# Two expert layers around an attention layer on one core: zero pads, weight splitting, table semaphore and down weights rearranged

## The chip, the core and the metric

The kernel runs on one core of a Trainium2 chip. Its engines are PE (TensorE, matrix products; PEld is its weight loading), ACT (ScalarE), DVE (VectorE), POOL (GpSimd) and SP (SyncE, which here issues most of the DMAs). Each has its own queue of instructions, taken in order; semaphores order them between the engines. The metric is the device time of one execution in microseconds (us); less is better.

## The reference

A batch of 16 sequences of 1024 tokens with 256 values goes through an expert layer, attention, and the same expert layer again, each added to its input.

```python
x = x + 0.5 * ffn(layernorm(x))
x = x + attn(layernorm(x))
x = x + 0.5 * ffn(layernorm(x))

def ffn(x):     # 8 experts, 2 for each token, no token dropped
    w, i = top_k(x @ router_w + router_b, 2);  w = softmax(w)
    # tokens sorted by expert, then by ragged products:
    y = (silu(xs @ we_gate[e]) * (xs @ we_up[e])) @ we_down[e]
    # each y times its w, added back at its token

def attn(x):    # 16 heads of 16
    lat = (x @ W_k + x @ W_v) @ W_down_kv
    k, v, q = lat @ W_up_k, lat @ W_up_v, x @ W_q
    s = (q k^T / 16) * exp(-0.01 |t - t'|)
    return softmax(s) @ v @ W_o
```

## The kernel before

**Expert layer (class `Moe`, tags m1 and m2).** Tokens are routed into regions of a DRAM buffer `xs`, one for each expert (and, in the second layer, for each of four parts of the tokens, cut at groups 15, 25 and 30 of 32). Behind a region's last row 128 rows of zeros are written (`pad`, L326 to L332), so that the blocks of 128 rows that follow read nothing stale. A table on the chip holds for every block its expert and its place. A block goes through a loop that every engine writes out in its own order (`tensor` L335, `scalar` L418, `vector` L463), j counting the blocks:

- TensorE: the gate-up product of block j (L396, six matmuls of 512 columns), the transposes of h of block j-1 (L404), the transposes of x of block j+2 (L385), the down product of block j-2 (L413, six matmuls of 256 columns).
- ScalarE: silu of j (L446), the rounded copy of x of j+2 (L437), the copy of y of j-2 out of PSUM (L456).
- VectorE: silu times up of j (L611), the rounded copy of h of j-1 (L618) and its rest (L620), the rest of x of j+2 (L588), and the adds that combine finished outputs (L599, L602) where the schedule has some.
- SP: the load of a block (L286), the store of its y (L305).

Products of fp32 values are made from a rounded high part and the rest: high times high, high times rest, rest times high (`HALVES`). So weights too lie in the chip as two tiles, `wgu[0]`, `wgu[1]` and `wdn[0]`, `wdn[1]`; 24 shares of them are loaded by SP (L324), rounded by ScalarE (L460) and their rest taken by VectorE (L635). Gate and up weights of an expert are columns side by side; the high part and the rest of the down weights lie in two tiles.

In the second layer GpSimd gathers each token's two y rows back (L699) while later blocks run, for 15 groups of 512 tokens in the first stretch, 10 in the second, 5 in the third and 2 at the end; each group has two add steps in VectorE's loop, in two blocks that follow each other.

**Attention (class `Attention`).** `order` writes a plan of items; every engine walks it and does its own part of each item. At the start SP loads the tables of the gathered rows (`load_tables`) and the tokens (`load_tokens`), with one semaphore `x_in` for both, and then constants. GpSimd gathers the first layer's y rows (L1622) once all three loads have landed. VectorE sets constants, adds the gathered rows (L1418), normalizes (L1440 to L1427), and multiplies the projections by the decay (L1560). In the long middle TensorE's scores and weighted sums of 128 pairs of heads run in 8 steps a pair (1038 steps in all), and the finished tokens are normalized again, routed (`r_` items) and scattered into `xs` for the second layer. `last_order` (L932) orders the last batch's output and routing; from its first item on, one share of the second layer's weights goes behind each item (`share`, `share_in`), and behind the last share come the zero pads of the first 24 regions (`pads`). Then `Moe.sync` waits for the table (L583 writes it) and loads the first eight blocks (L286).

Of the kernel before, what the change touches and what calls it, by code (L numbers as in the profile page):

```python
# [19 lines left out]
E = 8  # L20
# [92 lines left out]
class Moe:  # L113
# [3 lines left out]
    def __init__(self, nc, sig, NT, xin, out, xs, ys, cst, w, begin, tag, tables=None, routes=None):  # L117
# [17 lines left out]
        self.wdn = [sb(f"wdn{i}", [128, 2, E * D], F32R) for i in range(2)]  # L135
# [48 lines left out]
        self.pad_rows, self.tabled = sig.new("m_pad_rows", 2 if self.routed else 1), sig.new("m_tabled", 1)  # L184
# [6 lines left out]
        self.y_done, self.y_taken = (sig.new("m_" + n, NB) for n in ("y_done", "y_taken"))  # L191
# [9 lines left out]
        for x in range(E):  # L201
            for h in range(2):
                self.shares.append((w["gu"[h]][x], [t[:].rearrange("p k (e h n) -> p k e h n", e=E, h=2)[:, :, x, h, :] for t in self.wgu]))
            self.shares.append((w["d"][x], [t[:].rearrange("p k (e n) -> p k e n", e=E)[:, :, x, :] for t in self.wdn]))
# [38 lines left out]
    def sync(self, e, w):  # L243
# [56 lines left out]
        if self.routed:  # L300
            self.pad(e, w, range(self.NR - E, self.NR), 2)
# [33 lines left out]
    def tensor(self, e, w, bank):  # L335
# [53 lines left out]
        for j in range(NB + 2):  # L389
            if j < NB:  # L390
                expert[j] = e.value_load(self.tabE[0:1, j:j + 1], min_val=0, max_val=E - 1)
                gu = bank[2 + j % 2]
                w.wait_ge(*self.xg_lo.at(j + 1))
                w.wait_ge(*self.h_done.at(j - 1))
                for k, (p, q) in enumerate(HALVES):
                    ins = e.matmul(gu, self.xgT[:, j % 3, p, 128 * (k // 3):128 * (k // 3) + 128],  # L396
                                   self.wgu[q][:, k // 3, bass.ds(expert[j] * 512, 512)], start=(k == 0), stop=(k == 5))
                ins.then_inc(self.gu_done.sem, 1)
            if 1 <= j < NB + 1:
                i = j - 1  # L400
                w.wait_ge(*self.h_done.at(i + 1))
                w.wait_ge(*self.h_split.at(i - 1))
                for k in range(2):
                    ins = e.transpose(bank[4 + i % 2][:, 128 * k:128 * k + 128], self.hb[:, i % 2, 128 * k:128 * k + 128], self.ident[:])  # L404
                ins.then_inc(self.h_turned.sem, 1)
            if j + 2 < NB:
                turn_x(j + 2)
            if j >= 2:
                i = j - 2
                w.wait_ge(*self.h_split.at(i + 1))  # L410
                w.wait_ge(*self.y_taken.at(i - 1))
                for k, (p, q) in enumerate(HALVES):
                    ins = e.matmul(bank[6 + i % 2][:, 0:D], self.hT[:, i % 2, p, 128 * (k // 3):128 * (k // 3) + 128],  # L413
                                   self.wdn[q][:, k // 3, bass.ds(expert[i] * D, D)], start=(k == 0), stop=(k == 5))
                ins.then_inc(self.y_done.sem, 1)


    def scalar(self, e, w, bank):  # L418
# [23 lines left out]
        for j in range(NB + 2):  # L442
            if j < NB:
                w.wait_ge(*self.gu_done.at(j + 1))
                w.wait_ge(*self.h_done.at(j - 1))
                e.activation(self.sg[:, j % 2], bank[2 + j % 2][:, 0:256], ACT.Silu).then_inc(self.silu.sem, 1)  # L446
            if j == 4:
# [4 lines left out]
            if j >= 2:  # L452
# [3 lines left out]
                e.activation(self.yb[:, i % self.NYB], bank[6 + i % 2][:, 0:D], ACT.Copy).then_inc(self.y_taken.sem, 1)  # L456
# [6 lines left out]
    def vector(self, e, w, bank, own):  # L463
# [143 lines left out]
        for j in range(NB + 2):  # L607
# [96 lines left out]
class Attention:  # L704
# [4 lines left out]
    def __init__(self, nc, sig, x0, ys, tables, x1, x2, parts, mdram, xs, routes, cst, w, begin):  # L709
# [31 lines left out]

        self.RX, self.rxT = sb("RX", [128, 2, 2, D]), sb("rxT", [128, 2, 256])
# [17 lines left out]
        self.loaded, self.x_in = sig.new("a_loaded", 16 * 17), sig.new("a_x_in", 48 * B)  # L760
        self.y_in, self.x1_out = sig.new("a_y_in", 256 * B - 128), sig.new("a_x1_out", 16 * B)
        self.y_first = sig.new("a_y_first", 128)
# [20 lines left out]
    def order(self):  # L783
# [4 lines left out]
        begun, late, outs, route, after, split = {0}, [], [], [], [], None  # L788
# [21 lines left out]
        for s in range(-8 - LEAD, 8 * NPAIR + 2):  # L810
# [33 lines left out]
            yield from routing()  # L844
            for _ in range(2 if s < 48 else 1):
# [7 lines left out]
            if 0 < s <= 8 * NPAIR:  # L853
                wp, wk = divmod(s - 1, 8)
                yield ("W", wp, wk)
                if wk == 7:
                    late.append((wp, self.norm_order(wp)))
        yield ("next",)
        shares = iter([("share_in", 0), ("share_in", 1), ("share_in", 2)] + [
            item for i in range(24) for item in ((("share_in", i + 3),) if i < 21 else ()) + (("share", i), None)] + [("pads",), None])  # L860
# [8 lines left out]
        for item in self.last_order():  # L869
            yield item  # L870
            yield from share()
# [60 lines left out]
    def last_order(self):  # L932
# [5 lines left out]
        yield from (("res", b, 0), ("res", b, 1), ("oturn", b, 0, 0), ("oturn", b, 0, 1), ("out", b, 0), ("store", b, 0), ("res", b, 2), ("out", b, 1), ("store", b, 1), ("res", b, 3), ("oturn", b, 1, 0), ("oturn", b, 1, 1))  # L938
        yield from do(0, "r_stats", "r_newton", "r_center")
# [120 lines left out]
    def sync(self, e, w):  # L1060
# [15 lines left out]
        for kind, *at in self.plan:  # L1076
# [52 lines left out]
            if kind == "pads":  # L1129
                self.following.pad(e, w, range(self.routes.NR - E), 1)  # L1130
# [16 lines left out]
    def load_tables(self, e, b):  # L1147
        e.dma_start(self.yib[:], self.tables[0][:, 8 * b:8 * b + 8, :]).then_inc(self.x_in.sem, 16)
        e.dma_start(self.gab[:], self.tables[1][:, 8 * b:8 * b + 8, :]).then_inc(self.x_in.sem, 16)
# [243 lines left out]
    def vector(self, e, w, ps, bank, own):  # L1393
        XR, ve, mv = self.XR, self.ve, self.mv
        fence(w, self.begin)
        e.memset(self.kst[96:99, :, :, :], 1.0).then_inc(self.ones_set.sem, 1)
        e.memset(self.V[:, :, :, :, 16:17], 1.0).then_inc(self.v_ones.sem, 1)
        e.memset(bank[4], 0.0).then_inc(self.v_zero.sem, 1)
        w.wait_ge(*self.loaded.at(272))
        first, fin, base, NR = self.routes.first, self.routes.fin, self.base, self.routes.NR  # L1400
        e.tensor_copy(self.tri[:], self.trif[:])
        e.memset(self.ones[:], 1.0).then_inc(self.r_consts.sem, 1)
        k = own.end(e.tensor_scalar_mul(first[:], self.misc[:, 0:NR], float(self.routes.CAP)))
        w.wait_ge(*k)
        based = own.end(e.tensor_copy(base[:, 0, :], first[:, 0:E]))
        e.tensor_tensor(self.wk[:], self.wk[:], self.wv, ALU.add).then_inc(self.w_ready.sem, 1)
        e.tensor_scalar_mul(self.wq[:], self.wq[:], 1.0 / 16.0).then_inc(self.w_ready.sem, 1)
        last, z = None, 0
        for kind, *at in self.plan:
            if kind == "add" and not at[0]:  # L1410
                _b, half, k = at
                rows = (self.rows2 if half else self.rows).rearrange("p (t k) d -> p t k d", k=2)
                w.wait_ge(*self.x_in.at(48))
# [78 lines left out]
            if kind == "pads":  # L1492
                w.wait_ge(*based)
                w.wait_ge(*self.following.loaded.at(48))
                self.following.pad_at(e, w, own, slice(0, self.routes.NR - E))
# [111 lines left out]
    def gpsimd(self, e, w, own):  # L1607
# [3 lines left out]
        for kind, *at in self.plan:  # L1611
            if kind == "gather":
                b, half, t = at
                rows = self.rows if b or not half else self.rows2
                w.wait_ge(*self.x_in.at(48 * (b + 1)))
# [8 lines left out]
            if kind == "add" and at[0]:  # L1624
                b, half, k = at
                w.wait_ge(*self.y_in.at(128 * (2 * b + half)))
# [180 lines left out]
```

## Time and profile before

| | |
|---|---|
| median of 3 runs | 5844.03 us (5838.21 to 5853.16) |
| the profiled execution | 5847.86 us, of which the span 5846.0 |
| first expert layer's blocks | from 360 to 1036 us |
| attention, long middle | from 1160 to 4970 us |
| second expert layer's blocks | from 5045 to 5806 us |
| TensorE busy | 5331.6 us (91% of the span) |
| VectorE busy | 4635.0 us (79%) |
| ScalarE busy | 3293.6 us (56%) |
| GpSimd busy | 2830.1 us (48%) |

The profile is of one execution. Its times count from the span's start; L12 is line 12 of the kernel. A row of the timeline merges like instructions that follow each other (x6); a bracket gives the engine's idle time before it and what ended it. Matmuls are pipelined, so a row's length is more than the time by which it moves the next one; the spacing of starts is the better measure.

### The profile page before, as it was taken

What the parts mean: (1) busy time and instruction counts of PE and PEld (TensorE: products, weight loads), DVE (VectorE), ACT (ScalarE), POOL (GpSimd) and SP (SyncE); (2) the same over time, 40 slices, a digit from 0 to 9 for tenths busy, and PEclk for the clock granted to TensorE, in tenths of its full rate; (3) what the DMA queues carried; (4) which work ended last, traced back from release to release, by engine and by line L of the source; (5) the groups of instructions that cost most, each with busy time, mean ns of one, the idle gap of its engine ahead of it and who ended that gap; (6) DMA issues with size and microseconds to landing.
All of it is one profiled execution on the core that took longest, in us unless ns stands there. A gap on an engine that the chain in (4) does not pass through costs nothing.

```text
span 5846.0 us, 114802 instructions
## 1 busy us (share of the span) xinstructions
PE 5331.6 (91%) x35920; PEld 3207.8 (55%) x35920; DVE 4635.0 (79%) x14385; ACT 3293.6 (56%) x6565; POOL 2830.1 (48%) x2873
## 2 busy tenths in 40 slices
PE   5559999389999999999999999999999999699997
PEld 5548888134444444444444444444444444588886
DVE  7735555478989899889888988888888997556776
ACT  1124444246676666666766667666666766344443
POOL 6740000354757647566576575664756423300455
PEclk9999999689999999999999999999999999799998
DMA  5533333544555545555455555554555543434777
GB/s 173 172 110 105 105 105 103 140 96 89 131 108 124 124 101 131 110 117 135 103 123 121 108 128 109 115 126 100 129 109 112 116 81 63 153 105 123 234 244 228
DMA packets 538668, 731.97 MB, mean 125 GB/s; under 512 B 80313, under 2 KB 454369, under 8 KB 538081
## 3 DMA queue, kind: packets, MB, share of 16 engines
q1 hardware_dynamic: 488928, 590.35, 41.9%
q0 software_dynamic: 49152, 134.28, 7.6%
q8 instruction: 309, 5.06, 0.4%
q14 instruction: 279, 2.28, 0.1%
HBM read 426.83 MB, written 297.53 MB: 124 GB/s over the span
## 4 chain that ended last, share of the span: by engine, by line
PE 72%; POOL 11%; DVE 8%; issue 4%; ACT 1%; DMA 1%; SPq 1%; POOLq 0%; DVEq 0%; ACTq 0%
PE psum L1320 14%; PE psum L1165 13%; PE psum L396 13%; PE psum L1174 10%; PE psum L413 6%; POOL xs L658 4%; DVE at_mx L1462 4%; PE psum L1178 3%; POOL at_xT L1622 2%; PE psum L385 2%; PE psum L404 2%; PE psum L1223 2%; PE psum L1296 2%; POOL at_Sd L1700 1%; ACT at_P L1385 1%
## 5 line engine op out<-in xcount | busy, mean ns | idle before, releaser
L1385 ACT ACTIVATE at_P<-psum 128x512 f32<-128x512 f32 x4096 | 2123.9, 602 | 1020.7 <-PE psum L1174 540.7
L1462 DVE TENSOR_REDUCE at_mx<-psum 128x4 f32<-128x512 f32 x3584 | 2218.9, 681 | 179.9 <-PE psum L1165 174.2
L1165 PE MATMUL psum<-at_kst,at_qst 96*128 96x128 bf16 (+3 forms) x7168 | 1597.0, 293 | 69.4 <-DVE at_mx L1462 46.0
L1174 PE MATMUL psum<-at_qst,at_kst 99*128 99x512 bf16 (+3 forms) x5120 | 1462.1, 318 | 41.6 <-ACT at_P L1385 41.6
L1165 PEld LDWEIGHTS psum<-at_kst,at_qst 96*128 96x128 bf16 x7168 | 618.1, 98 | 1326.6 <-DVE at_mx L1462 547.7
L1320 PE MATMUL psum<-at_P,at_V 128*17 128x512 f32 x8192 | 1092.7, 605 | 0.0
L1700 POOL TENSOR_TENSOR at_Sd<-at_Sd,at_m 128x1024 f32<-128x1024 f32 x256 | 484.2, 1897 | 844.8 <-DVE at_m L1471 840.9
L1174 PEld LDWEIGHTS psum<-at_qst,at_kst 99*128 99x128 bf16 x5120 | 491.1, 98 | 181.4 <-ACT at_P L1385 66.6
L1178 PE MATMUL psum<-at_ident,at_Sd 128*128 128x128 f32 x2048 | 565.3, 276 | 0.0
L1457 DVE CUSTOM_DVE_ANT_0 at_Sd<-psum,at_Dm 128x128 f32<-128x128 f32 x2048 | 442.5, 286 | 86.2 <-PE psum L1165 85.8
L699 POOL DMA_INDIRECT m2Y<-ys,m2yi x256 | 245.6, 960 | 512.1 <-ACT m2X L456 433.1
L396 PE MATMUL psum<-m2wgu,m2xgT 128*128 x1728 | 456.0, 399 | 7.0 <-issue 4.7
L396 PE MATMUL psum<-m1wgu,m1xgT 128*128 x1584 | 414.1, 396 | 0.5 <-issue 0.5
L1660 POOL TENSOR_TENSOR at_pt<-at_qs,at_pt 128x1024 bf16<-128x1024 f32 x120 | 256.0, 2133 | 224.7 <-ACT at_pt L1357 223.2
L396 PEld LDWEIGHTS psum<-m2wgu,m2xgT 128*128 128x128 f32 x1728 | 306.4, 189 | 68.2 <-issue 16.5
L1357 ACT ACTIVATE at_pt<-at_qs 128x1024 bf16<-128x1024 f32 x256 | 273.9, 1071 | 114.5 <-POOL at_qs L1660 44.1
L1622 POOL DMA_INDIRECT at_xT<-ys,at_yib x248 | 245.0, 988 | 190.7 <-PE psum L1223 119.3
L1660 POOL TENSOR_TENSOR at_qs<-at_qs,at_pt 128x1024 f32<-128x1024 f32 x120 | 256.5, 2137 | 140.1 <-ACT at_pt L1357 138.4
L1610 POOL MEMSET at_half<- 128x8 f32 x1 | 0.1, 105 | 666.2 <-issue 666.2
L1178 PEld LDWEIGHTS psum<-at_ident,at_Sd 128*128 128x128 f32 x2048 | 290.3, 142 | 56.0 <-issue 0.3
L611 DVE TENSOR_TENSOR m1X<-m1X,psum 128x256 f32<-128x256 f32 x264 | 111.3, 421 | 263.3 <-ACT m1X L446 263.3
L396 PEld LDWEIGHTS psum<-m1wgu,m1xgT 128*128 128x128 f32 x1584 | 279.1, 188 | 49.1 <-issue 1.2
(267 smaller groups left out, 7957.1 us busy)
## 6 DMA issues: line engine op xcount, KB each, us to landing
parts<-at_pt SPq DMA_DIRECT2D x768, 128.0 KB
at_qst<-parts SPq DMA_DIRECT2D x768, 128.0 KB
at_kst<-parts SPq DMA_DIRECT2D x128, 384.0 KB
m2X<-xs SPq DMA_DIRECT2D x288, 128.0 KB, 2.2
ys<-m2X SPq DMA_DIRECT2D x288, 128.0 KB, 1.8
m1X<-xs SPq DMA_DIRECT2D x264, 128.0 KB, 2.1
ys<-m1X SPq DMA_DIRECT2D x264, 128.0 KB, 1.7
at_kst<-parts SPq DMA_DIRECT2D x128, 256.0 KB
```

Of the source, the lines that this page charges most:

```text
L396: ins = e.matmul(gu, self.xgT[:, j % 3, p, 128 * (k // 3):128 * (k // 3) + 128], self.wgu[q][:, k // 3, bass.ds(expert[j] * 512, 512)], st ...
L413: ins = e.matmul(bank[6 + i % 2][:, 0:D], self.hT[:, i % 2, p, 128 * (k // 3):128 * (k // 3) + 128], self.wdn[q][:, k // 3, bass.ds(expert ...
L1165: ins = e.matmul(bank[z % 4][:, col - 512 * u:col - 512 * u + ln], self.qst[0:96, s, side, 128 * t:128 * t + 128], self.kst[0:96, s, 1 - s ...
L1174: ins = e.matmul(turns[a % 3][:, q0 - 512 * qh:q0 - 512 * qh + ln], self.kst[0:99, s, side, 128 * kb:128 * kb + 128], self.qst[0:99, s, 1 ...
L1178: ins = e.transpose(turns[a % 3][:, 128 * (kb % 4):128 * (kb % 4) + 128], self.Sd[:, (2 * p + hh) % 4, kb, :], self.ident[:])
L1320: ins = e.matmul(V[c:c + 17, :], self.V[:, b % 2, kb, 2 * (p % 8) + hh, :], self.P[:, self.p_slot(p, kb, hh) % NP, 512 * qh:512 * qh + 512 ...
L1385: e.activation(self.P[:, i % NP, 512 * qh:512 * qh + 512], turns[a % 3], ACT.Exp).then_inc(self.taken.sem, 1)
L1457: ins = e.tensor_tensor_reduce(self.Sd[:, (2 * p + hh) % 4, 4 * u + t, :], of[:, t], self.Dm[:], 1.0, LOWEST, ALU.mult, ALU.max, accum_out ...
L1462: e.tensor_reduce(self.mx[:, p % 2, hh, 8 * o + 4 * u:8 * o + 4 * u + 4], of, op=ALU.max, axis=AX.X).then_inc(self.s_read.sem, 1)
L1622: e.indirect_dma_start(rows[:, 2 * t + k, :], None, self.ys, bass.IndirectOffsetOnAxis(ap=self.yib[:, 4 * half + t, k:k + 1], axis=0)).the ...
L1660: e.tensor_tensor(pt[:, j % 2, 2] if c else self.qs[:, i % 2], self.qs[:, i % 2], pt[:, j % 2, c], ALU.subtract).then_inc(self.part_lo.sem, 1)
L1700: e.tensor_tensor(sd, sd, self.m[:, p % 2, 8 * hh:8 * hh + 8].rearrange("p (t o) -> p t o", o=1).to_broadcast([128, 8, 128]), ALU.subtract ...
```

## The change

Five things change. The down weights lie in one tile, high part and rest side by side, so that the high part of h meets both in one matmul of 512 columns, and the rest of h the high part in one of 256: four matmuls instead of six. Their two halves of 256 columns in PSUM are added behind: ScalarE copies the first, VectorE adds the second. ScalarE makes the rounded copy of h that VectorE made. The zero pads of the first 24 regions are written inside attention, eight after each of the first three parts is routed, one to a step, from a zero tile and an index tile of attention's own. The weight shares of the second layer begin behind the sixth item of `last_order` (their first three loads before it), and a few items there change places. The tables have a semaphore `t_in` of their own, for which the gathers wait; the adds wait for `x_in` as well. VectorE's constants at attention's start move behind the first half's adds, and the memset of the ones rows of `kst` behind the centring.

```diff
-        self.wdn = [sb(f"wdn{i}", [128, 2, E * D], F32R) for i in range(2)]
+        self.wdn = sb("wdn", [128, 2, E * 2 * D], F32R)
...
-                for k, (p, q) in enumerate(HALVES):
-                    ins = e.matmul(bank[6 + i % 2][:, 0:D], self.hT[:, i % 2, p, 128 * (k // 3):128 * (k // 3) + 128],
-                                   self.wdn[q][:, k // 3, bass.ds(expert[i] * D, D)], start=(k == 0), stop=(k == 5))
+                for k in range(2):
+                    for p, n in ((0, 2 * D), (1, D)):
+                        ins = e.matmul(bank[6 + i % 2][:, 0:n], self.hT[:, i % 2, p, 128 * k:128 * k + 128],
+                                       self.wdn[:, k, bass.ds(expert[i] * 2 * D, n)], start=(k == 0 and p == 0), stop=(k == 1 and p == 1))
...
@@ Moe.scalar, behind silu @@
+            if 1 <= j < NB + 1:
+                i = j - 1
+                w.wait_ge(*self.h_turned.at(i + 1))
+                w.wait_ge(*self.y_done.at(i - 1))
+                e.activation(self.hT[:, i % 2, 0], bank[4 + i % 2][:, 0:256], ACT.Copy).then_inc(self.h_hi.sem, 1)
...
-                e.activation(self.yb[:, i % self.NYB], bank[6 + i % 2][:, 0:D], ACT.Copy).then_inc(self.y_taken.sem, 1)
+                e.activation(self.yb[:, i % self.NYB], bank[6 + i % 2][:, 0:D], ACT.Copy).then_inc(self.y_copied.sem, 1)
...
@@ Moe.vector @@
-                w.wait_ge(*self.h_turned.at(i + 1))
+                w.wait_ge(*self.h_hi.at(i + 1))
-                k = own.end(e.tensor_copy(self.hT[:, i % 2, 0], bank[4 + i % 2][:, 0:256]))
-                w.wait_ge(*k)
...
             if j + 2 < NB:
                 split_x(j + 2)
+            if j >= 2:
+                i = j - 2
+                w.wait_ge(*self.y_copied.at(i + 1))
+                e.tensor_tensor(self.yb[:, i % self.NYB], bank[6 + i % 2][:, D:2 * D], self.yb[:, i % self.NYB], ALU.add).then_inc(self.y_taken.sem, 1)
             combine(j)
...
+                    if item[0] == "r_rank" and 4 * item[1] + item[2] + 1 in [2 * c for c in self.routes.cuts[1:-1]]:
+                        part = self.routes.cuts.index((4 * item[1] + item[2] + 1) // 2) - 1
+                        yield ("padrows", part)
+                        pads.extend(range(E * part, E * part + E))
...
             yield from routing()
+            if pads:
+                yield ("pad", pads.pop(0))
...
-        for item in self.last_order():
+        for n, item in enumerate(self.last_order()):
             yield item
-            yield from share()
+            if n >= 5:
+                yield from share()
...
@@ Attention.sync @@
-            if kind == "pads":
-                self.following.pad(e, w, range(self.routes.NR - E), 1)
+            if kind == "pad":
+                x = at[0]
+                w.wait_ge(*self.pad_set.at(1))
+                w.wait_ge(*self.pad_rows.at(x // E + 1))
+                r = e.value_load(self.padi[0:1, x:x + 1], min_val=0, max_val=self.routes.NR * self.routes.CAP - 128)
+                e.dma_start(self.xs[bass.ds(r, 128), :], self.pzero[:]).then_inc(self.following.padded.sem, 16)
...
@@ Attention.vector @@
-        e.memset(self.kst[96:99, :, :, :], 1.0).then_inc(self.ones_set.sem, 1)
...
+            if kind == "latent" and not at[0]:
+                e.memset(self.kst[96:99, :, :, :], 1.0).then_inc(self.ones_set.sem, 1)
+                e.memset(self.pzero[:], 0.0).then_inc(self.pad_set.sem, 1)
             if kind == "add" and not at[0]:
                 _b, half, k = at
+                if half and not k:
+                    w.wait_ge(*self.loaded.at(272))
+                    e.tensor_tensor(self.wk[:], self.wk[:], self.wv, ALU.add).then_inc(self.w_ready.sem, 1)
...
-                w.wait_ge(*self.x_in.at(48))
+                w.wait_ge(*self.x_in.at(16))
+                w.wait_ge(*self.t_in.at(32))
...
@@ Attention.gpsimd, gather @@
-                w.wait_ge(*self.x_in.at(48 * (b + 1)))
+                w.wait_ge(*self.t_in.at(32 * (b + 1)))
```

## Rows read from the trace of the kernel before

**Rows 1.** Stages: stretch, length, busy (instructions) of PE, PEld, DVE, ACT, POOL, clock, DMA share, GB/s.

```profile
360.00:1036.00 676.00, 673.11 (x4217) 586.94 (x4217) 401.47 (x1060) 307.89 (x794) 13.64 (x16) 1.00 0.33 104
...
1160.00:4970.00 3810.00, 3667.30 (x25854) 1768.70 (x25858) 3366.10 (x10351) 2550.50 (x4719) 2220.67 (x2173) 0.98 0.51 112
```

**Rows 2.** Timeline of one block, first layer: start us, us, engine, line, operation, out<-in, count, idle.

```profile
802.31 0.38 PE L404 MATMUL psum<-m1ident,m1X 128*128 128x128 f32 x2
...
802.53 0.38 PE L385 MATMUL psum<-m1ident,m1X 128*128 128x128 f32 x2
...
802.67 0.95 PE L413 MATMUL psum<-m1wdn,m1hT 128*128 x6
802.93 0.42 DVE L611 TENSOR_TENSOR m1X<-m1X,psum 128x256 f32<-128x256 f32 x1 [0.99 <-ACT m1X L446]
...
803.27 0.42 DVE L618 CAST m1hT<-psum 128x256 fp32r<-128x256 f32 x1
...
803.46 1.56 PE L396 MATMUL psum<-m1wgu,m1xgT 128*128 x6
803.65 0.39 ACT L456 ACTIVATE m1X<-psum 128x256 f32<-128x256 f32 x1 [0.32 <-PE psum L413]
...
804.86 0.38 PE L404 MATMUL psum<-m1ident,m1X 128*128 128x128 f32 x2
```

**Rows 3.** Stages, for the gate-up matmuls of L396 alone: busy of PE and PEld.

```profile
5080.00:5395.00 315.00, 192.68 (x744) 131.63 (x744) 1.00 0.35 108
5395.00:5764.00 369.00, 217.92 (x823) 144.90 (x823) 1.00 0.78 242
```

**Rows 4.** Timeline of blocks in the second layer while a group is combined.

```profile
5406.32 1.56 PE L396 MATMUL psum<-m2wgu,m2xgT 128*128 x6
...
5406.75 0.42 DVE L618 CAST m2hT<-psum 128x256 fp32r<-128x256 f32 x1
...
5407.20 0.42 DVE L620 TENSOR_TENSOR m2hT<-psum,m2hT 128x256 fp32r<-128x256 f32 x1
...
5409.05 1.65 PE L396 MATMUL psum<-m2wgu,m2xgT 128*128 x6
...
5410.36 0.42 DVE L620 TENSOR_TENSOR m2hT<-psum,m2hT 128x256 fp32r<-128x256 f32 x1
...
5412.08 1.65 PE L396 MATMUL psum<-m2wgu,m2xgT 128*128 x6 [0.19 <-issue]
...
5414.72 1.55 PE L396 MATMUL psum<-m2wgu,m2xgT 128*128 x6
```

**Rows 5.** Timeline of attention's start, VectorE and GpSimd.

```profile
1043.54 10.30 DVE L1396 MEMSET at_kst<- 3x12288 bf16 x1 [7.69 <-issue]
...
1047.26 1.08 POOL L1622 DMA_INDIRECT at_xT<-ys,at_yib  x1 [5.99 <-DMA at_XR<-in_L_attn_x]
...
1078.44 2.67 DVE L1427 TENSOR_SCALAR at_XR<-at_XR,at_mv,at_rs 128x256 f32<-128x256 f32 x8 [2.94 <-POOL at_rs L1648]
...
1089.51 1.29 DVE L1560 TENSOR_TENSOR at_qs<-psum,at_decay 128x512 f32<-128x512 f32 x2 [8.40 <-PE psum L1223]
```

**Rows 6.** The chain that ended last, at both seams: start us, us, what.

```profile
1040.58 5.88 DMA at_XR<-in_L_attn_x
...
5038.19 1.87 DMA xs<-m2zero
```

**Rows 7.** Timeline of the seam into the second layer.

```profile
4975.71 0.63 ACT L460 ACTIVATE m2wgu<-m2wst 128x512 fp32r<-128x512 f32 x1 [4.22 <-DMA m2wst<-in_L_ffn_we_gate]
...
4991.05 0.58 ACT L1376 ACTIVATE at_OF<-psum 128x512 f32<-128x512 f32 x1
...
5011.91 26.61 SPq L332 DMA_DIRECT2D xs<-m2zero  x24
...
5035.14 0.47 DVE L583 TENSOR_SCALAR m2tabR<-m2tabI 1x288 int32<-1x288 int32 x1
...
5041.00 8.31 SPq L286 DMA_DIRECT2D m2X<-xs  x8
```

More of the change, by code:

```diff
@@ L183, in __init__ @@
         self.w_hi, self.w_lo = sig.new("m_w_hi", 24), sig.new("m_w_lo", 24)
-        self.pad_rows, self.tabled = sig.new("m_pad_rows", 2 if self.routed else 1), sig.new("m_tabled", 1)
+        self.pad_rows, self.tabled = sig.new("m_pad_rows", 1), sig.new("m_tabled", 1)
         self.bounded, self.tables_full = sig.new("m_bounded", 1), sig.new("m_tables_full", 1)
@@ L190, in __init__ @@
         self.h_turned, self.h_split = (sig.new("m_" + n, NB) for n in ("h_turned", "h_split"))
-        self.y_done, self.y_taken = (sig.new("m_" + n, NB) for n in ("y_done", "y_taken"))
+        self.y_done, self.y_copied, self.y_taken = (sig.new("m_" + n, NB) for n in ("y_done", "y_copied", "y_taken"))
+        self.h_hi = sig.new("m_h_hi", NB)
         self.events = {} if tables else self.schedule()
@@ L203, in __init__ @@
                 self.shares.append((w["gu"[h]][x], [t[:].rearrange("p k (e h n) -> p k e h n", e=E, h=2)[:, :, x, h, :] for t in self.wgu]))
-            self.shares.append((w["d"][x], [t[:].rearrange("p k (e n) -> p k e n", e=E)[:, :, x, :] for t in self.wdn]))
+            self.shares.append((w["d"][x], [self.wdn[:].rearrange("p k (e q n) -> p k e q n", e=E, q=2)[:, :, x, q, :] for q in range(2)]))
     def route_memory(self, sb):
@@ L300, in sync @@
         if self.routed:
-            self.pad(e, w, range(self.NR - E, self.NR), 2)
+            self.pad(e, w, range(self.NR - E, self.NR), 1)
         for j in range(NB + 2):
@@ L787, in order @@
         gather, units = [(b, self.gather_order(b)) for b in range(1, B)], [(b, self.unit_order(b)) for b in range(1, B)]
-        begun, late, outs, route, after, split = {0}, [], [], [], [], None
+        begun, late, outs, route, after, split, pads = {0}, [], [], [], [], None, []
         def advance(queue):
@@ L857, in order @@
                     late.append((wp, self.norm_order(wp)))
+        yield from (("pad", r) for r in pads)
         yield ("next",)
-        shares = iter([("share_in", 0), ("share_in", 1), ("share_in", 2)] + [
-            item for i in range(24) for item in ((("share_in", i + 3),) if i < 21 else ()) + (("share", i), None)] + [("pads",), None])
+        yield from (("share_in", 0), ("share_in", 1), ("share_in", 2))
+        shares = iter([
+            item for i in range(24) for item in ((("share_in", i + 3),) if i < 21 else ()) + (("share", i), None)])
         def share():
@@ L937, in do @@
             return ((kind, b, t2) for kind in kinds)
-        yield from (("res", b, 0), ("res", b, 1), ("oturn", b, 0, 0), ("oturn", b, 0, 1), ("out", b, 0), ("store", b, 0), ("res", b, 2), ("out", b, 1), ("store", b, 1), ("res", b, 3), ("oturn", b, 1, 0), ("oturn", b, 1, 1))
-        yield from do(0, "r_stats", "r_newton", "r_center")
+        yield from (("res", b, 0), ("res", b, 1), ("oturn", b, 0, 0), ("oturn", b, 0, 1), ("out", b, 0), ("store", b, 0), ("res", b, 2), ("out", b, 1), ("store", b, 1))
+        yield from do(0, "r_stats", "r_newton")
+        yield from (("res", b, 3), ("oturn", b, 1, 0), ("oturn", b, 1, 1))
+        yield from do(0, "r_center")
         yield from (("out", b, 2), ("store", b, 2))
@@ L1491, in vector @@
                 self.following.split_weight(e, w, at[0])
-            if kind == "pads":
+            if kind == "padrows":
+                at_ = slice(E * at[0], E * at[0] + E)
                 w.wait_ge(*based)
-                w.wait_ge(*self.following.loaded.at(48))
-                self.following.pad_at(e, w, own, slice(0, self.routes.NR - E))
+                k = own.end(e.tensor_scalar(self.padf[:, at_], fin[:, at_], self.misc[:, 32:33], None, ALU.add))
+                w.wait_ge(*k)
+                e.tensor_copy(self.padi[:, at_], self.padf[:, at_]).then_inc(self.pad_rows.sem, 1)
             if kind == "r_pick" and at[0] == B - 1:
@@ L1625, in gpsimd @@
                 b, half, k = at
+                w.wait_ge(*self.x_in.at(16 * (b + 1)))
                 w.wait_ge(*self.y_in.at(128 * (2 * b + half)))
```

26 lines of the change are left out of this document (14 added, 12 removed).

## The prediction

> **What bounds the kernel now.** I read the busy table by stage first, then one block of an expert stage in the timeline, then the chain of waits at the two seams between the stages. In the first expert layer TensorE is busy for 673.11 of 676 us, in attention for 3667.30 of 3810 us [rows 1]; what other engines do there is covered unless it makes TensorE wait. A block of 128 routed rows takes 804.86 - 802.31 = 2.55 us on TensorE without a gap: two transposes of h, two of x, six down matmuls, six gate-up matmuls [rows 2]. The second layer holds the same pace until its outputs are combined: 744 gate-up matmuls (124 blocks) in 315 us are 2.54 us a block, then 823 (137 blocks) in 369 us are 2.69 [rows 3]; the 0.15 more makes 20 us. In the timeline it is a pattern that recurs for each of the 25 groups combined there: two block starts late by 0.19 and 0.49 us, a third by 0.1 [rows 4]. At the seam into attention GpSimd sits idle for 5.99 us before its first gather, until the token load has landed [rows 5, 6]. At the seam into the second layer SP issues 24 zero pads for 26.61 us and only then loads rows [rows 7]. So: two seams, one pattern, and a block rate to look for.
>
> **The change part by part.**
>
> *Down weights side by side.* Six matmuls of 256 columns become two of 512 and two of 256: 1536 columns both times. The gate-up matmuls have 512 columns: (804.86 - 803.46)/6 = 0.233 us each [rows 2]. The down group starts at 802.67 by the row, but the two x transposes before it started at 802.53 and the two h transposes took 802.53 - 802.31 = 0.22, so TensorE is free for it at 802.75 and it takes 0.71, or 0.118 each. After: 2 x 0.233 + 2 x 0.118 = 0.70. That saves 0.01 at most, 552 blocks: 0 to 5 us, and I take 0. The other reading, by the row's start (0.79/6 = 0.132 each), would save 0.06 a block, 33 us; it is the far end. In the other direction a 256-column matmul beside a 512-column one could take 0.132: +0.03 a block, +15 us.
> By the Trainium skill ("TensorE: Matmul & The Clock Gate", Back-to-back issue gap) a warm matmul costs its columns at the full clock plus a fixed 2.5 ns, so two fewer would save 5 ns a block, an estimate of 3 us in all; rows 2 have 0.233 against 0.118, cost by column and no fixed part that shows, and the sum goes by the rows.
>
> *Splitting h and adding y.* VectorE loses the cast of h (0.42) and gains the add of the second half of y (like the multiply, which also reads PSUM and SBUF: 0.42). ScalarE gains the h copy (like its y copy, 0.39), so it has four of 0.39 = 1.56 in 2.54 [rows 2]. Waits added: ScalarE waits for the h transposes, with the x copy and the y copy queued behind; VectorE waits for the h copy and for the y copy, with the combining adds and the next multiply queued behind. In the quiet pattern the y copy starts at 803.65. Before it now stand silu, h copy and x copy; the h transposes end near 802.7, so h copy runs to about 803.35, x copy to 803.75, y copy 803.8 to 804.2, y add to 804.65. The next multiply comes at 802.93 + 2.54 = 805.47: 0.8 us of cover, cost 0. Stores of y come 0.45 later; six buffers cover that, except once at the tail of each layer: +0.8 us together. If the cover is gone, every block pays.
>
> *The same edit while outputs are combined.* There VectorE is late, and the down matmuls wait for the split of h; the next gate-up group goes 1.43 us after it (split ends 5407.62, group 5409.05), then 1.30 (5410.78, 5412.08) [rows 4]. With the copy on ScalarE the subtraction takes the place of the cast: 0.45 earlier (5406.75 against 5407.20), less 0.1 because the y add of the step before pushes the combining adds back. So first start: split end 5407.27 + 1.43 = 5408.70, under the 5406.32 + 2.54 = 5408.86 that TensorE needs anyway: the 0.19 goes. Second: VectorE's step is no longer (four instructions either way, the dependent pair gone), so the split ends about 0.48 earlier, 5410.30, and the group starts at 5411.6 to 5411.7 where 5411.40 is possible: 0.2 to 0.3 late instead of 0.49, and the 0.1 stays. Late next is still VectorE. Gain 0.35 to 0.48 a group, 25 groups: 9 to 12, I take 10.5; bounds 0 (the multiply, not the split, holds TensorE) and 20 (all of it goes).
>
> *Gather tables on their own semaphore.* The first gather starts at 1047.26; the token load landed at 1046.46 [rows 6], so 0.8 of the idle 5.99 is its own start and 5.2 goes. The gathers are issued back to back, so the last rows, the second adds and the centring come 5.2 earlier. The constants' preparation on VectorE now stands between the halves; its wait for the last load is over before that. But the key tile's memset, 10.30 us on VectorE, before at 1043.54 beside the loads, now stands behind the centring [rows 5]: centring ends 1081.11 - 5.2 = 1075.9, memset and the small zero tile end at 1086.5, and the first decay product, at 1089.51 before, can start 3.0 earlier, not 5.2. Gain 3.2 (the second product need no longer wait for TensorE); bounds 0 and 5.2.
> The gathers now run beside the token load. By the Trainium skill ("DMA: Bandwidth & Descriptors", Issuing engines are not separate DMA queues) DMAs of all issuers share the same engines and interleave, so what the gathers win the load loses; no row of before shows the two together. It is the third rival's ground, not a term.
>
> *Zero pads inside attention.* SP's 24 pads (1.11 us each by 26.61/24) leave the seam [rows 7]. The first row load then waits only for its table, ready at 5035.61; it followed the last pad's landing (5040.06) by 0.94 [rows 6, 7], so it goes at 5036.55 instead of 5041.00: 4.45. In attention the pads stand one to a step of 3.7 us (3810 us over 1038 steps) in SP's queue; the first of each eight waits for VectorE's pad rows, and behind it are SP's stacks, sends and the maxima's round trip. VectorE works through the same order, so SP waits no longer than the step. Cover: TensorE's 96% busy; cost 0, at worst the 26.6 us. GpSimd's adds of later batches now wait for the token load themselves, with gathers queued behind; that load is issued ahead of the tables that the gathers wait for, so it costs 0.
>
> *Weights' splitting later.* Twenty-four loads, copies and subtractions are not fewer, they begin five places later. ScalarE's copy of the second pair of transposed outputs ran at 4991.05 behind ten share copies [rows 7]; now seven stand before it. The fourth load is issued behind the first store and so later, which gives back part. I take 2.8: two of the three places, by the 1.4 us that a share takes there (the first share's copy started at 4975.71, and the 15.3 us to 4991.05 hold ten of them and the first pair of copies, 1.2). Bounds: 4.2 gained (three places, no load late) and 3 lost (two shares' worth, where the last weights land later and hold everything). The seam's 4.45 and this add: 7.2.
>
> **Sum.** 0 - 10.5 - 3.2 - 7.2 + 0.8 = -20.1 us. The profiled execution took 5847.86 us (span 5846.0 and 1.86 around it), so 5827.8 for it; it lies 3.8 above the median of the runs shown, 5844.03, so the predicted time is 5824.
>
> **Rivals.**
> 1. The matmuls get cheaper: the 0.06 a block by the row's start. For it: the row's start. Against it: TensorE starts of the down group lie on the end of the transposes. 5824 - 33 = 5791.
> 2. Slower: VectorE's wait for the y copy becomes the loop's bound. Place: y add, with the next multiply behind. It decides once the y add ends more than 0.8 us later than worked out; each 0.1 beyond costs 0.1 x 552 = 55 us: 5824 + 55 = 5879. For it: ScalarE now has four copies in strict order with a wait for TensorE ahead of two of them. Against it: 1.56 us of work in 2.54.
> 3. The gains at seams or in the pattern are not given: the multiply holds TensorE in the combining steps (no 10.5), 5834; or the gathers slow the load and the late weights hold the second layer (3.2 and half of 7.2 gone), 5831. For it: the memset now on the path, the load of the fourth share behind a store. Also in this case: the pads done early but SP waiting for something else, such as the last weight; about 5829.
>
> **How the numbers follow.** Forecast 0.60, own range 5814 to 5832; rival 1 0.10; rival 2 0.09; rival 3 0.21. What can be told from no change here is 0.3%, 17.5 us: under 5826.5 is faster. Of the forecast's 0.60 three quarters lie there (0.45), with rival 1 0.55; the rest of it and rival 3 make 0.36; slower 0.09. Range 5806 to 5838: it leaves out rival 1's end and rival 2 and some of the forecast's edges.
>
> **What would show it.** Right: blocks of 2.54 us in both layers; in the combining steps one late start of about 0.3 us per group; first gather right behind GpSimd's small memset, VectorE without a gap between centring, key memset and decay product; the first row load within 1 us of its table. Wrong: a block under 2.50 us or over 2.57; row loads that wait for a weight; TensorE idle in attention while SP issues a pad.

## The result and the profile after

The changed kernel takes 5813.68 us (median of 6 runs, 5806.44 to 5824.20) against 5842.55 for the kernel before beside it (6 runs, 5838.21 to 5853.16): ratio 0.9951, 95% interval 0.9938 to 0.9964, so 28.9 us faster. A second comparison, in which both kernels were slower, gave 5836.66 against 5862.75, ratio 0.9946 (0.9931 to 0.9961). A ratio here is not the quotient of the two medians, and where they differ the text goes by the ratio and its interval. The forecast was 20.1 us. The profiled execution of after has a span of 5804.6 us.

Line numbers shift with the change: the gate-up matmuls are now L397, the down group L415, the subtraction of h L625, its copy on ScalarE L453, the add of y L631, the gathers L1656, the row loads L287.

First one block of the first layer, timeline, as in [rows 2]. The down group has four matmuls instead of six:

```profile
803.10 0.38 PE L405 MATMUL psum<-m1ident,m1X 128*128 128x128 f32 x2
...
803.31 0.38 PE L386 MATMUL psum<-m1ident,m1X 128*128 128x128 f32 x2
...
803.45 0.94 PE L415 MATMUL psum<-m1wdn,m1hT 128*128 x4
803.58 0.38 ACT L453 ACTIVATE m1hT<-psum 128x256 fp32r<-128x256 f32 x1
...
804.23 1.56 PE L397 MATMUL psum<-m1wgu,m1xgT 128*128 x6
```

From the down group's row to the gate-up's it is 804.23 - 803.45 = 0.78 us, where [rows 2] have 0.79. The pace of the layer is 2.54 us a block as before.

Next the second layer by stretches, gate-up matmuls alone, the stretches as far behind the layer's first gate-up group as those of [rows 3] (17 us earlier by the clock):

```profile
5063.00:5378.00 315.00, 193.83 (x749) 131.94 (x750) 1.00 0.35 109
5378.00:5747.00 369.00, 225.06 (x862) 152.42 (x861) 1.00 0.84 258
```

749 matmuls for 744 in the first: 2.52 us a block. 862 for 823 in the second, where outputs are combined: 2.57 instead of 2.69. From the first to the last gate-up group of the layer it is 734.4 us instead of 760.1. Three blocks with combining adds in them (VectorE L606 and L609), which answer to [rows 4]:

```profile
5397.07 1.55 PE L397 MATMUL psum<-m2wgu,m2xgT 128*128 x6
...
5398.03 0.87 DVE L606 SCALAR_TENSOR_TENSOR m2X<-m2Y,m2G,m2X 128x256 f32<-128x256 f32 x2
...
5398.94 0.88 DVE L609 SCALAR_TENSOR_TENSOR m2X<-m2Y,m2G,m2X 128x256 f32<-128x256 f32 x2
...
5399.59 1.55 PE L397 MATMUL psum<-m2wgu,m2xgT 128*128 x6
...
5400.07 0.42 DVE L625 TENSOR_TENSOR m2hT<-psum,m2hT 128x256 fp32r<-128x256 f32 x1
...
5402.11 1.57 PE L397 MATMUL psum<-m2wgu,m2xgT 128*128 x6
```

The starts are 2.52 and 2.52 us apart: no late start is left in this group.

The start of attention, timeline, against [rows 5]:

```profile
1042.20 0.10 POOL L1644 MEMSET at_half<- 128x8 f32 x1 [667.09 <-issue]
1042.98 1.08 POOL L1656 DMA_INDIRECT at_xT<-ys,at_yib  x1 [0.68 <-POOL at_half L1644]
...
1058.92 3.40 DVE L1450 SCALAR_TENSOR_TENSOR at_XR<-at_xT,at_gab,at_XR 128x256 f32<-128x256 f32 x8 [15.80 <-DMA at_xT<-ys,at_yib]
...
1075.60 2.67 DVE L1459 TENSOR_SCALAR at_XR<-at_XR,at_mv,at_rs 128x256 f32<-128x256 f32 x8 [2.94 <-POOL at_rs L1683]
...
1080.89 10.30 DVE L1430 MEMSET at_kst<- 3x12288 bf16 x1 [2.62 <-issue]
...
1091.49 2.42 DVE L1594 TENSOR_TENSOR at_qs<-psum,at_decay 128x512 f32<-128x512 f32 x4
```

and two pieces of the chain that ended last, there:

```profile
1051.87 6.92 DMA at_xT<-ys,at_yib
1058.92 1.70 DVE at_XR L1450 x4
```

By the clock of the span the first gather starts 4.3 us sooner, the centring 2.8 sooner, and the decay product 2.0 us later than in [rows 5], straight behind the memset. But the first layer's last gate-up group starts 0.77 us later in this profile (1032.61, before 1031.84); counted from there the gather is 5.05 sooner, the centring 3.6 sooner and the decay product 1.2 later. The eighth gather is issued at 1051.87 and lands 6.92 us later, beside the load of the weights and constants.

The seam into the second layer, against [rows 7]:

```profile
4977.29 0.58 ACT L1403 ACTIVATE at_OF<-psum 128x512 f32<-128x512 f32 x1
...
5022.09 0.28 DVE L590 TENSOR_SCALAR m2tabR<-m2tabI 1x288 int32<-1x288 int32 x1
5023.49 8.50 SPq L287 DMA_DIRECT2D m2X<-xs  x8
5027.81 2.92 PE L397 MATMUL psum<-m2wgu,m2xgT 128*128 x6
```

The first row load goes 1.1 us after its table (5022.37). From the start of attention's last weighted-value matmul (4959.80) to this gate-up group it is 68.0 us; before, 74.8. ScalarE's copy of the second pair of transposed outputs, the first row here, comes 17.5 us behind that matmul; before, 20.8.

### The profile page after: what moved, and what is told of

It reads as the page before. It is cut to its first block, busy times and chain, and to the rows that moved or that the text cites. A ratio compares the mean times of both kernels' runs of the same rounds, so it can differ in the third digit from the quotient of the medians.

```text
span 5804.6 us, 112624 instructions
## 1 busy us (share of the span) xinstructions
PE 5307.8 (91%) x34816; PEld 3144.3 (54%) x34816; DVE 4626.3 (80%) x14390; ACT 3386.0 (58%) x7117; POOL 2829.2 (49%) x2873
## 4 chain that ended last, share of the span: by engine, by line
PE 72%; POOL 11%; DVE 9%; issue 4%; ACT 1%; DMA 1%; SPq 1%; POOLq 0%; DVEq 0%; ACTq 0%
PE psum L1347 14%; PE psum L1192 13%; PE psum L397 13%; PE psum L1201 10%; PE psum L415 6%; POOL xs L667 4%; DVE at_mx L1494 4%; PE psum L1205 3%; POOL at_xT L1656 2%; PE psum L386 2%; PE psum L405 2%; PE psum L1250 2%; PE psum L1323 2%; POOL at_Sd L1735 1%; ACT at_P L1412 1%
## 5 line engine op out<-in xcount | busy, mean ns | idle before, releaser
L397 PE MATMUL psum<-m2wgu,m2xgT 128*128 x1728 | 452.7, 397 | 0.1
L397 PE MATMUL psum<-m1wgu,m1xgT 128*128 x1584 | 415.9, 397 | 0.3 <-issue 0.3
L397 PEld LDWEIGHTS psum<-m2wgu,m2xgT 128*128 128x128 f32 x1728 | 306.8, 189 | 66.5 <-issue 2.3
L1384 ACT ACTIVATE at_pt<-at_qs 128x1024 bf16<-128x1024 f32 x256 | 274.0, 1071 | 110.6 <-DMA parts<-at_pt 42.4
L1656 POOL DMA_INDIRECT at_xT<-ys,at_yib x248 | 244.5, 986 | 190.2 <-PE psum L1250 130.6
L397 PEld LDWEIGHTS psum<-m1wgu,m1xgT 128*128 128x128 f32 x1584 | 279.9, 189 | 60.2 <-issue 1.0
```

The source lines that it names most:

```text
L1656: e.indirect_dma_start(rows[:, 2 * t + k, :], None, self.ys, bass.IndirectOffsetOnAxis(ap=self.yib[:, 4 * half + t, k:k + 1], axis=0)).the ...
```

## Experiments

Twelve runs. "Seam" is from attention's last weighted-value matmul to the first gate-up group of the second layer, "layer" from the first to the last gate-up group of the second layer, both from start to start in each run's profile. With the kernel before they are 74.8 and 760.1.

**Expert layer alone.** All hunks of the diff in the expert layer (`wdn`, `h_hi`, `y_copied`), the rest as before.

> The kernel before with only the expert layer's edit (down weights side by side, h copied by ScalarE, second half of y added by VectorE). Theory A, from the two traces: nearly all of the second layer's 25.7 us (first to last gate-up group 760.1 before, 734.4 after) is this edit, so 5842.5 - 25.7 + 2.4 (longer tails of both layers) = about 5819, ratio 0.996. Theory B, the prediction's sizes: -10.5 + 0.8, about 5833, ratio 0.9983. Theory C: the second layer's gain comes with the edits in attention (fewer transfers left beside it); then this run stays within 5 us of before.

Measured: 5823.79 against 5840.89, ratio 0.9971 (0.9959 to 0.9983): -17.1. Layer 743.9. Theory A in kind, between A and B in size; C falls.

**Only ScalarE's copy of h.**

```
... ScalarE's copy, as in the change
-                w.wait_ge(*self.h_turned.at(i + 1))
+                w.wait_ge(*self.h_hi.at(i + 1))
...
-                k = own.end(e.tensor_copy(self.hT[:, i % 2, 0], bank[4 + i % 2][:, 0:256]))
-                w.wait_ge(*k)
```

> The kernel before with one piece of the edit: ScalarE copies h, VectorE only subtracts; six down matmuls of 256 columns stay and there is no add of y. Theory A1 (the gain is VectorE's dependent pair cut to one instruction): combining steps lose their late starts, first to last gate-up group of the second layer about 738 us, time about 5821. Theory A2 (the gain is in the matmuls side by side): the second layer keeps 755 us or more, time 5835 or more. The prediction's size for this piece alone: -10.5 and a little more, since no add of y pushes the combining adds back: about 5830.

Measured: 5824.63, ratio 0.9973 (0.9960 to 0.9985): -16.3. Layer 739.5. The same stretches, gate-up matmuls alone:

```profile
5089.00:5404.00 315.00, 192.84 (x744) 131.52 (x744) 1.00 0.35 108
5404.00:5773.00 369.00, 224.41 (x864) 152.84 (x864) 1.00 0.82 257
```

744 in the first as before, 864 instead of 823 in the second: the quiet pace is unchanged and nearly all of the lateness is gone (2.56 us a block in the second stretch). A1 stands.

**Only the down weights side by side, with the add of y.**

```
-                for k, (p, q) in enumerate(HALVES):
...
+                for k in range(2):
+                    for p, n in ((0, 2 * D), (1, D)):
...
+                e.tensor_tensor(self.yb[:, i % self.NYB], bank[6 + i % 2][:, D:2 * D], self.yb[:, i % self.NYB], ALU.add).then_inc(self.y_taken.sem, 1)
```

> The kernel before with the other piece: down weights side by side (two matmuls of 512 and two of 256 columns) and the add of y's second half on VectorE, which also keeps the cast of h. Theory A1: the matmuls give nothing in the first layer and at most 0.018 us a block in the second (5 us), while VectorE has one instruction of 0.4 us more in each combining step, three steps in each of 25 groups: up to 30 us slower, 5850 to 5870. Theory A2: faster than before by 10 us or more.

Measured: 5860.93, ratio 1.0033 (1.0021 to 1.0045): 20.0 slower. Layer 770.4.

```profile
5090.00:5405.00 315.00, 193.85 (x750) 131.95 (x750) 1.00 0.35 109
5405.00:5774.00 369.00, 211.60 (x800) 140.00 (x798) 1.00 0.75 234
```

750 in the first stretch (2.52 a block, so the matmuls give 0.02 there), 800 in the second (2.77): with the cast still on VectorE the extra add makes the combining steps later. A1 stands. The two pieces (-16.3 and +20.0) do not add up to the whole edit (-17.1): what the add of y costs depends on whether the cast is still in VectorE's queue.

**Everything but the expert layer.**

> The changed kernel with the expert layer as before (six down matmuls, VectorE casts h, no add of y); the attention's edits stay: pads inside attention, weights' splitting later, gather tables' own semaphore with the key memset behind the centring. Prediction's sizes: -3.2 - 7.2, about 5832. By the traces: seam into the second layer -6.8, start of attention between +1 and -2: about 5835. If the 8 us by which the attention's middle was shorter in the profile of after belong to these edits, about 5827.

Measured: 5837.39, ratio 0.9996 (0.9987 to 1.0005). Layer 761.2, seam 66.5. The seam's gain is there in the profile; of these 8 us the medians show 3.5 and the ratio 2.3, with an interval that reaches from -8 to +3.

**The change again.**

> The changed kernel once more, unchanged, for a second profile and time. Theory C1: attention's middle (3702 us in the profile before, 3694 in that of after, from an early to the last score matmul) differs only by how often the granted clock falls there (13 falls, 68 us, against 9 falls, 48 us), which is chance: then this profile may hold 9 to 17 falls and 3694 to 3708 us. Theory C2: the pads inside attention make the falls fewer: 11 or fewer, 3698 us or less. Second layer first to last gate-up group: 734 us if the add of y costs nothing, up to 744 (as with the expert layer's edit alone) if what it costs varies by execution. Time 5810 to 5820.

Measured: 5836.66, ratio 0.9946. Layer 738.1, seam 68.2. Attention's middle holds 26 falls of the clock, 130 us at 1.2 GHz, and lasts 3721.9 us where the first profile of after has 3694.2. C2 falls. So does C1's range of 9 to 17 falls, though not what it says of the length (last section). The layer lies in the range expected, 734 to 744. The time does not (5810 to 5820), and in this comparison only the ratio tells: 0.9946, against 0.9951 in the first.

**Key memset early again** (one line back to the head of VectorE's program).

> The changed kernel with one thing undone: the key tile's memset (10.30 us) stands at the start of attention on VectorE again, where the profile of after shows 15.8 us of idle time before the first add. Theory A (the memset behind the centring ate the gathers' gain): the first decay product comes when TensorE has the product, about 3 us sooner than 1091.49, and the time falls by about 3 to 5 us against after, to about 5809. Theory B (the following sends set the time of the first scores): decay sooner, first scores not, no gain.

Measured: 5826.15, ratio 0.9938 (0.9925 to 0.9951), against 0.9946 for the change in the same comparison. Timeline:

```profile
1042.97 10.30 DVE L1423 MEMSET at_kst<- 3x12288 bf16 x1 [6.17 <-issue]
...
1057.25 3.38 DVE L1450 SCALAR_TENSOR_TENSOR at_XR<-at_xT,at_gab,at_XR 128x256 f32<-128x256 f32 x8 [2.82 <-DMA at_xT<-ys,at_yib]
...
1073.92 2.67 DVE L1459 TENSOR_SCALAR at_XR<-at_XR,at_mv,at_rs 128x256 f32<-128x256 f32 x8 [2.94 <-POOL at_rs L1683]
1076.59 0.27 DVE L1431 MEMSET at_pzero<- 128x256 f32 x1
...
1084.99 1.29 DVE L1594 TENSOR_TENSOR at_qs<-psum,at_decay 128x512 f32<-128x512 f32 x2 [8.13 <-PE psum L1250]
```

The memset lies in the idle time before the first add. The decay product waits for TensorE again, 54.0 us behind the first layer's last gate-up group where after has 58.9 in both profiles: 4.9 earlier; first scores at 101.1 against 103.7 and 105.8. Theory A in the trace. The time's gain, 0.0008 (4.7 us), is of the size expected, but the intervals overlap.

Not all of the 4.9 is the memset. The eight matmuls ahead of the product that the decay waits for take 3.68 and 3.62 us in the two profiles of after, at a granted clock of 0.50 (1.2 GHz), and 1.94 with the memset early, at 1.00 (2.4 GHz). First after, then the early memset:

```profile
1082.78 3.68 PE L1238 MATMUL psum<-at_xT,at_wkv 128*64 128x512 f32 x8 [0.78 <-ACT at_xT L1373]
```

```profile
1081.11 1.94 PE L1238 MATMUL psum<-at_xT,at_wkv 128*64 128x512 f32 x8 [0.78 <-ACT at_xT L1373]
```

So 1.7 of the 4.9 is the clock and about 3 the memset. The clock does not go with the place of the memset: two kernels below have the memset early and 3.68 there, and their decay product at 55.5 and 56.2 instead of 54.0; everything but the expert layer has the memset late and 1.94, and there the product is ready but VectorE is in the memset until it ends (58.4). What sets the moment at which the clock rises is open.

**Pads alone in attention.**

> The kernel before with the pads alone inside attention (own zero tile and pad rows, one pad to a step). Prediction: the seam into the second layer 4.45 us shorter (about 70.4 from the last W product to the first gate-up group instead of 74.8), attention unchanged, time -4.5, about 5837. Rival: SP's pads hold its sends in attention and the time is 5841 or more. Theory C2 on the clock: 11 falls or fewer in attention's middle; C1: any number from 9 to 17.

Measured: 5861.34 against 5862.75, ratio 0.9988 (0.9970 to 1.0005). Seam 69.9: -4.9. The time cannot tell that from nothing. Attention's middle 3721.0 us with 26 falls: again no fewer falls with the pads, and more than the 17 of C1.

**Start of attention alone.**

> The kernel before with the start of attention alone changed (tables on their own semaphore, constants' preparation between the halves, key memset behind the centring; no small zero tile). Prediction: -3.2, about 5838. By the trace of after: first gather 4.3 earlier, but the eighth lands no earlier beside the load (6.92 us), centring about 2.8 earlier, decay product 0 to 2 later: time between -1 and +2, about 5841.

Measured: 5863.30 against 5862.75, ratio 0.9992 (0.9978 to 1.0006). Decay product 58.1 us behind the first layer's last gate-up group (before 57.7), first scores 103.4 (before 103.5). As the trace said: the 3.2 is not there.

**Order at the seam alone.**

```
-        for item in self.last_order():
+        for n, item in enumerate(self.last_order()):
             yield item
-            yield from share()
+            if n >= 5:
+                yield from share()
... and the third residual load moved in `last_order`
```

> The kernel before with the order at the seam alone: weights' splitting begun five places later, third residual load behind the first statistics; the 24 pads stay in the seam. Prediction: 2.8 us off the seam (74.8 from the last W product to the first gate-up group, so 72.0). By the runs so far (68.0 with pads and order, 69.9 with the pads alone): 1.9, so 72.9. Rival: the pads, which SP issues after the last weight load, start later by what the splitting does and keep the seam at 74 to 76.

Measured: 5869.66 against 5862.48, ratio 1.0022 (1.0006 to 1.0038). Seam 77.6, so 2.8 longer. Timeline:

```profile
5027.93 27.62 SPq L332 DMA_DIRECT2D xs<-m2zero  x24
...
5045.58 0.29 DVE L583 TENSOR_SCALAR m2tabR<-m2tabI 1x288 int32<-1x288 int32 x1
...
5057.86 5.95 SPq L286 DMA_DIRECT2D m2X<-xs  x6
```

The table is ready 61.7 us behind attention's last weighted-value matmul instead of 65.4. But the 24 pads, last in the written order behind the weights, begin at 5027.93 instead of 5011.91 and hold the row loads for 12 us beyond the table. The rival stands: this part gains only when the pads are out of the seam.

**Weights' splitting seven places later still; residual loads first; both.** All with the memset early.

```
-            if n >= 5:
+            if n >= 12:
```

> The changed kernel with the key memset early, and the weights' splitting begun seven places later still (twelve instead of five). Theory A: ScalarE's copy of the second pair of transposed outputs, in the profile with the early memset at 4987.53 behind share copies that wait for their loads (idle 4.26 and 2.75 us), comes 6 to 8 us earlier, and the seam falls from 67.9 to about 62. Theory B: the last weights come late and hold the first row blocks: seam 68 or more.

> The changed kernel with the key memset early, and the first two residual loads issued ahead of the constants and the first weight loads of the next layer. In the profile with the early memset they are issued at 4973.05, behind six loads (2.8 us), and land 4.6 us later, and the first output add waits 5.21 us for one. Theory A: the first add comes 3 to 5 us sooner, but the second pair of copies still waits for weights, so the seam gains 0 to 3 (65 to 68). Theory B: the outputs' whole chain moves, seam 63 to 65.

> Both of these: residual loads first, splitting begun at the twelfth place. Theory A: the two add up, seam about 59 to 61, time about 7 us under the version with the early memset alone (ratio to before about 0.9925). Theory B: the last weights or the routing chain hold, seam 64 to 68.

Measured: seams 63.8, 66.6 and 62.1 (67.9 with the memset alone); times 5822.55, 5833.50 and 5830.19 against 5862.48, ratios 0.9943 (0.9925 to 0.9960), 0.9953 (0.9938 to 0.9968), 0.9953 (0.9937 to 0.9970). The seam falls as theory A has it for the first two, in direction and about in size; together 5.8 instead of the 7 to 9 expected. No gain over the memset alone shows in the times. In the profiles the layer, 741.2, 741.6 and 744.3 instead of 736.5, takes 5 to 8 us back, which is within what it differs by from one execution of this edit to another, and the clock falls 5, 26 and 21 times in attention instead of 16: differences of this kind are as large as the gain at the seam. The version with the memset early (0.9938) is the lowest ratio of all, but not told apart from the change itself.

## Why the prediction was right and where it was not

**Down weights side by side: 0 taken, about -5 measured.** The reading of [rows 2] held: the cost goes by column, and the 0.06 a block of rival 1 is refuted. Over some 100 blocks each the group takes 0.786 before and 0.783 after in the first layer, and in the second 0.796 and 0.780. That is 0.016 for 288 blocks, nearly 5 us, in one layer and not the other; why only there is not shown. The bound of -33 was far off. The Trainium skill's fixed 2.5 ns a matmul ("TensorE: Matmul & The Clock Gate", Back-to-back issue gap; the section gives it for a matmul by itself) made an estimate of 3 us, nearer than the 0 taken. It would be 5 ns a block in both layers alike, and these runs have 3 in the first and 16 in the second.

**Combining steps: -10.5 taken, -11 to -21 measured.** This is the term that was mis-sized. The mechanism is the one named: the copy of h leaves VectorE, and the subtraction stands where the cast stood. What failed is the sentence on the second start, "0.2 to 0.3 late instead of 0.49, and the 0.1 stays". The copy alone takes the layer from 760.1 to 739.5, which was the far bound of 20: of 68 block starts that are more than 0.06 us late in the second stretch of [rows 3] it leaves 7. The three late starts weren't three costs to be shortened one by one. The rows show how one hands on to the next: in [rows 4] the two gate-up groups that begin late take 1.65 us and the others 1.55 or 1.56, because behind a gap the first two matmuls start 0.33 us apart instead of 0.23. So the 0.1 of the third block, and 0.1 of the second's 0.49, are what the late start ahead of them left behind, and go with it. The add of y gives a part back that differs by execution: the seven profiles with the expert layer's whole edit have 734.4 to 744.3 us, mean 740.0; less the matmuls' 5 that makes 15 for this term in the mean, and 10 to 34 late starts are left. In one of them, in the profile of the expert layer alone, two groups start 2.97 us apart (5680.59 and 5683.56): VectorE's multiply stands behind a pair of combining adds (5680.93) and ends at 5682.15, and TensorE's transposes of h begin at 5682.20. There the multiply holds TensorE, the place that rival 3 named. Why the number of these starts differs by execution is not shown.

**Start of attention: -3.2 taken, 0 measured.** Counted from the first layer's last gate-up group the first gather comes 5.05 earlier, as forecast. Two steps behind it failed. "The last rows, the second adds and the centring come 5.2 earlier": the gathers interleave with SP's loads; the first add comes 0.8 earlier (26.3 us behind that group instead of 27.1), and the second adds and the centring 3.6. That is the third rival's ground, and the rule of the Trainium skill cited there ("DMA: Bandwidth & Descriptors", Issuing engines are not separate DMA queues) agrees with the trace: the eighth gather took 6.92 us, the last three, when SP's loads had landed, 2.7 to 2.8, and the load of `wo` 7.44 instead of 5.92. The token load itself lost nothing (5.67 us, before 5.88). And "memset and the small zero tile end at 1086.5": the memset begins 2.62 us after the centring, with no wait that the profile names, and ends at 1091.2, so the decay product is 1.2 later than before. With the memset put back the product comes 4.9 sooner, 1.7 of it by the clock.

**Pads and order: -7.2 taken, -6.8 measured.** 4.45 for the pads was 4.9 alone, and 68.0 against 69.9 makes 1.9 for the order in place of 2.8; 2.8 is what the table gained (62.6 us behind attention's last weighted-value matmul instead of 65.4). What the two terms hid is that the second depends on the first: alone it costs 2.8. The pads' cover in attention held: over 14 profiles attention's middle lies within 2 us of a line in the time at half clock, whether pads run in it or not.

**Tails: +0.8 taken.** From the last gate-up group to the end it is 42.4 and 41.5 in the two profiles against 40.9; from the first layer's last gate-up group to the token load 9.1 against 8.7. About the size.

**Sum.** In the first pair of profiles second layer -25.7, seam -6.8, tail +1.5, attention ahead of the seam -11.2 and the first layer +0.8 make the 41.4 between the spans, not 29: 8 of it are attention's middle, which had 9 falls of the clock instead of 13, and nearly 4 lie between the first scores and that middle, 1.6 in the second profile of after. These parts come and go with the execution. By the means it is -15 - 5 - 6.8 + 1 and 0 at the start, -26, inside both intervals (-21 to -36, -23 to -40). So the time came out lower than forecast by the combining steps and the matmuls, less the start. The terms missed by 4.5 and 5 one way and 3.2 the other; that the sum came as near as it did is in part luck. Of what was to show it: blocks of 2.54 us hold in the first layer (2.52 in the second), the first gather stands behind GpSimd's small memset, the first row load 1.1 us behind its table and behind no weight; the late start of 0.3 us in a group and VectorE without a gap did not come. Rival 2's wait for the copy of y never became the loop's bound; the start's part of rival 3 came true.

## What to carry to other kernels

When one engine's queue sets several late starts in a row, a move at the head of the queue takes away the whole train: size it by the train, not by the first start. An instruction that is free because it stands in idle time (the key memset) is not free once it is moved; before moving it, look for the idle time that it leaves. Two edits at one seam are to be sized together: begun later, the weights' splitting gains only if nothing waits in the same queue behind the last load.

## What was not expected of the hardware

Attention's length follows the granted clock. TensorE is busy for 3395 to 3397 of the same 3500 us in each profile; what differs is how many matmuls it gets through. The clock falls from 2.4 to 1.2 GHz for 3.4 or 6.8 us at a time, 5 to 26 times in that stretch. Over 14 profiles, from an early to the last score matmul, it takes 3680 us and 0.32 us more for each us at the lower clock: 3688 us with 27 us of it, 3722 with 130. The kernels before, after, after again and with the splitting at the twelfth place, in this order (stretch 1400 to 4900, TensorE; the columns behind the busy time are clock, DMA share, GB/s):

```profile
1400.00:4900.00 3500.00, 3396.26 (x24173) 0.99 0.52 114
```

```profile
1400.00:4900.00 3500.00, 3396.36 (x24237) 0.99 0.52 115
```

```profile
1400.00:4900.00 3500.00, 3397.23 (x24027) 0.98 0.51 115
```

```profile
1400.00:4900.00 3500.00, 3394.93 (x24286) 1.00 0.52 115
```

The kernel before took 5840.89 in one comparison and 5862.75 in another; its falls in the second were not profiled, but the mean granted clock of every execution is on record: its median is 0.972 in the first and 0.967 in the second, and over 70 executions of this kernel 0.001 less goes with about 4 us more. Of the four kernels profiled in the second, three show 25 or 26 falls and the one with the memset early 16. What sets their number is open. For this kernel it makes more than most edits at its seams, so single profiles are to be compared by stage, not by span.

The memset's 2.62 us of idle time behind the centring, with no releaser, stays open too; with the memset elsewhere, the small zero tile follows the centring at once.
